# In even pairs of the last stage, ScalarE's exponentials ahead of its copy of the turned probabilities

### What is the reference?

```python
def _mha(q, k, v, Wq, bq, Wk, bk, Wv, bv, Wo, bo):
    ...
    scores = jnp.einsum('bqhd,bkhd->bhqk', qh, kh) / jnp.asarray(np.sqrt(dh), q.dtype)
    attn = jax.nn.softmax(scores, axis=-1)
    out = jnp.einsum('bhqk,bkhd->bqhd', attn, vh).reshape(Bq, Lq, Dm)
    return out @ Wo + bo
...
# x: 32 sequences x 128 tokens x 256; o: 32 x 16 slots x 256
out = _mha(x, o, o, c_Wq, c_bq, c_Wk, c_bk, c_Wv, c_bv, c_Wo, c_bo)
...
x = x + jnp.tanh(g_ffn[1]) * out
```

### What does the change do?

In even rounds ScalarE takes the exponentials of pair i first and then copies the turned probabilities of pair i - 1. In odd rounds the order stays. Nothing else changes; both instructions and their waits are the same.

```diff
+                def exponential(i):
+                    act.wait_ge(s_v.sem, s_v.at(i, "sub"))
+                    v = csc[:, i % 2].rearrange("p b d -> p (b d)")
+                    nc.scalar.activation(v, v, ACT.Exp).then_inc(e_a.sem, 1)
+
                 for i in range(N + 1):
...
+                    if i % 2 == 0:
+                        exponential(i)
                     if ok(i - 1):
                         act.wait_ge(t_p.sem, t_p.at(i - 1, "pT"))
                         before(act, o_p.sem, o_p.at(i - 3, "o"))
                         nc.scalar.copy(cpT[:, (i - 1) % 2].rearrange("p c t -> p (c t)"), ps[2][:, :]).then_inc(t_a.sem, 1)
-                    if ok(i):
-                        act.wait_ge(s_v.sem, s_v.at(i, "sub"))
-                        v = csc[:, i % 2].rearrange("p b d -> p (b d)")
-                        nc.scalar.activation(v, v, ACT.Exp).then_inc(e_a.sem, 1)
+                    if i % 2 == 1:
+                        exponential(i)
```

### What does the profiler show before the change?

How to read it: one execution, slowest core, us unless ns; L and a number is a source line. 1 busy time by engine, 2 the same in 40 slices (tenths; PEclk the granted TensorE clock), 3 DMA queues, 4 the chain that set the end, 5 groups by cost and what they waited for, 6 DMA issues and landing times.

```text
span 1300.0 us, 38189 instructions
## 1 busy us (share of the span) xinstructions
PE 1263.5 (97%) x14749; PEld 1129.6 (87%) x14749; DVE 879.6 (68%) x2366; ACT 798.6 (61%) x1741; POOL 746.0 (57%) x833
## 2 busy tenths in 40 slices
PE   9999999998999999999999998999999999999898
PEld 8888898886999999999999977889999998655476
DVE  5778888876665565556555037999999997321387
ACT  5666777664777777778775446666666665322454
POOL 2678888764777877787775044566666653100131
PEclk9999999999999999999999999999999999999999
DMA  6675555642777767776776711631111112599812
GB/s 219 239 246 180 193 195 173 208 164 93 263 227 236 218 212 226 225 224 216 229 234 229 312 50 46 225 114 52 51 51 55 51 51 79 204 427 426 331 59 74
DMA packets 103891, 237.51 MB, mean 183 GB/s; under 512 B 8992, under 2 KB 86176, under 8 KB 91296
## 3 DMA queue, kind: packets, MB, share of 16 engines
q1 hardware_dynamic: 97568, 218.29, 49.1%
q0 software_dynamic: 6144, 16.79, 4.0%
HBM read 174.22 MB, written 60.82 MB: 181 GB/s over the span
## 4 chain that ended last, share of the span: by engine, by line
PE 88%; DVE 5%; DMA 3%; issue 2%; ACT 1%; POOL 0%; SPq 0%; ACTq 0%; PEldq 0%; DVEq 0%; POOLq 0%
PE ps L2173 13%; PE psT L2158 7%; PE ps L716 6%; PE psS L693 5%; PE ps L1101 5%; PE psT L702 4%; PE ps L1043 4%; PE ps L2158 3%; PE psS L2158 3%; PE ps L1026 2%; PE ps L1060 2%; PE ps L966 2%; PE psT L708 2%; DMA arena<-wset_dram 2%; PE ps L2414 2%; PE ps L727 2%
## 5 line engine op out<-in xcount | busy, mean ns | idle before, releaser
L2126 POOL TENSOR_TENSOR wb_lo<-arena,wb_hi 128x2048 fp32r<-128x2048 f32 x64 | 296.8, 4638 | 93.3 <-ACT wb_hi L2249 93.3
L2173 PE MATMUL ps<-wb_hi,hT_hi 128*128 128x256 f32 x528 | 152.3, 288 | 0.4 <-DVE hT_lo L2304 0.4
L702 PE MATMUL psT<-arena 32*128 32x128 f32 x2048 | 148.5, 283 | 0.4 <-ACT arena L1278 0.4
L2173 PE MATMUL ps<-wb_lo,hT_hi 128*128 128x256 f32 x528 | 147.8, 280 | 0.0
L2173 PE MATMUL ps<-wb_hi,hT_lo 128*128 128x256 f32 x528 | 147.6, 280 | 0.0
L693 PE MATMUL psS<-arena 32*128 32x256 f32 x1024 | 138.2, 387 | 0.8 <-ACT arena L1357 0.4
L2249 ACT CAST wb_hi<-arena 128x1024 fp32r<-128x1024 f32 x128 | 130.7, 1045 | 13.4 <-DMA arena<-w_dram 13.4
L702 PEld LDWEIGHTS psT<-arena 32*128 32x128 f32 x2048 | 124.1, 186 | 1.1 <-issue 0.6
L1724 POOL TENSOR_TENSOR arena<-arena,eps_sb 128x1 f32<-128x1 f32 x94 | 23.6, 252 | 146.8 <-DVE arena L1595 106.5
L2314 DVE TENSOR_TENSOR arena<-ps,arena 128x512 f32<-128x512 f32 (+1 forms) x39 | 25.4, 651 | 115.0 <-PE ps L2173 74.6
L693 PEld LDWEIGHTS psS<-arena 32*128 32x128 f32 x1024 | 92.4, 185 | 11.6 <-issue 6.1
(11 more groups left out here) (528 smaller groups left out, 3871.8 us busy)
## 6 DMA issues: line engine op xcount, KB each, us to landing
arena<-wset_dram SPq DMA_DIRECT2D x24, 2048.0 KB, 15.0
xs_rows<-arena SPq DMA_DIRECT2D x33, 1024.0 KB, 5.9
arena<-w_dram SPq DMA_DIRECT2D x32, 1028.0 KB, 5.9
arena<-w_dram SPq DMA_DIRECT2D x32, 1024.0 KB, 5.9
arena<-w_dram SPq DMA_DIRECT2D x7, 2052.0 KB, 12.9
w_sb<-xs_rows SPq DMA_DIRECT2D x33, 256.0 KB, 2.8
xs_rows<-arena SPq DMA_DIRECT2D x33, 256.0 KB, 5.6
arena<-ctxT_dram SPq DMA_DIRECT2D x63, 128.0 KB, 3.3
```

What stands on the lines that cost most here:

```text
L702: nc.tensor.matmul(psT[:, b, j * P:(j + 1) * P], kbd_[p, (k - 1) % NK, c, par, :], qT[p, (k - 1) % 3, c, :], start=j == 0, stop=False, ski ...
L2126: nc.gpsimd.tensor_tensor(wb_lo[:, u % 2, part], wb_raw[:, u % 2, part], wb_hi[:, u % 2, part], ALU.subtract).then_inc(w_g.sem, 1)
L2173: last = nc.tensor.matmul(ps[5][:, t * D:(t + 1) * D], hp[:, f, t * P:(t + 1) * P], wp[:, f, :], start=f == 0 and t == 0 and n == 0, stop= ...
```

### What were the times without the change?

| | us |
|---|---|
| median of 3 runs | 1302.65 (1301.74 to 1304.87) |
| the profiled execution's own time | 1301.76 |
| its span | 1300.0 |
| last stage, two pairs | 8.46 |
| busy in 1260 to 1270: PE, DVE, ACT, POOL | 9.61, 8.86, 5.46, 3.08 |

### Faster or slower?

Change in run time: -0.38%.

The changed kernel takes 1296.62 us (median of 15 runs, 1294.55 to 1300.78); the kernel before, measured with it, 1301.40 us (median of 15 runs, 1298.02 to 1306.71). The ratio is 0.9962 with a 95% interval of 0.9953 to 0.9972: 0.38% faster, 3.6 to 6.1 us.

A forecast was written before the change was run, and what follows sets the result against it. TensorE was taken to bound the last stage. Seven even pairs at 0.17 to 0.3 us (1.2 to 2.1 us) plus a tail of 0.2 to 0.6 us gave near 1.9 us: 1300.8 us, range 1299.0 to 1302.9 us.

The forecast's parts named there:

- The main cause: Last stage, even pairs: exponentials ahead of the copy bring VectorE's normalisation some 0.77 us sooner, ending TensorE's wait before the transposes.
- what the wait costs TensorE: Before an even pair's transposes in the last stage: TensorE idles 0.39 us for VectorE's normalisation, all of which vanishes.
- what the later copy costs: Even rounds: the copy ends 0.2 us later, the output product's weight load waits that long; TensorE's net gain 0.17 to 0.3 us.
- The tail: Behind the last even pair's exponentials, where the chain runs through VectorE: another 0.2 to 0.6 us can be gained.
- The stated ceiling of 3.5 us: Most the mechanism could give in the last stage: 7 x 0.39 plus 0.77 us, under 0.3%; chance of more than 0.3% faster 0.08.
- The other side: ScalarE holds the ready copy for a late subtraction; output products and transposes slip some 0.4 us a pair, time near 1305.5 us.

### Why was the prediction wrong: the way was right, the size too small?

The forecast was 1300.8 us with a range of 1299.0 to 1302.9 us, from a gain of 1.9 us; measured were 1296.62 us and a gain of 4.8 us.

**The main cause, as forecast in kind.** In every even round of the last stage TensorE's transposes waited for VectorE's normalisation, because ScalarE, in program order, took the exponentials 0.82 us after VectorE had delivered their input, behind a copy. With the exponentials in front, two pairs take 7.96 instead of 8.46 us, and the stage 3.53 us less. The same swap in odd rounds alone took 1300.61 against 1300.59 us; the swap in four even rounds alone shortened the stage by 1.91 us; leaving out VectorE's reciprocal in even rounds instead, with GpSimd's multiplications of the keys cut to one slot of 16 so that they don't stand in the way, shortened two pairs from 8.44 to 8.12 us with the old order on ScalarE.

**The step that failed: what the wait costs TensorE.** The forecast took it to be the 0.39 us of idle time that the trace names. Rows of the kernel before said more:

```profile
1243.02 1.99 PE L2697 MATMUL ps<-arena 128*128 128x256 f32 x8
1244.85 0.60 PE L2678 MATMUL psT<-const,arena 128*128 128x128 f32 x4
...
1246.18 1.94 PE L2697 MATMUL ps<-arena 128*128 128x256 f32 x8
...
1248.51 0.42 PEld L2678 LDWEIGHTS psT<-const,arena 128*128 128x128 f32 x4 [0.79 <-DVE arena L2777]
1248.51 0.66 PE L2678 MATMUL psT<-const,arena 128*128 128x128 f32 x4 [0.39 <-DVE arena L2777]
```

In an odd round, without a wait, the transposes start 1.83 us after the output product (1243.02 to 1244.85); in an even round 2.33 us after it (1246.18 to 1248.51). The wait costs 0.50 us, between the 0.39 us named before the matmuls and the 0.79 us before their weight loads. The idle time is counted from the modelled end of the last matmul, and the product's 1.94 us of busy time reaches 0.11 us beyond the point at which the next matmul could have started. The changed kernel has 1.83 us in both rounds (1239.83 to 1241.66, 1243.05 to 1244.88). The Trainium skill (Perfetto Trace Analysis, Identifying the Most-Contended Engine) calls TensorE's matmul busy share a poor measure of how close it is to its limit, because matmuls are pipelined; this trace agrees that it misleads, with 9.61 us of 10 busy where 0.50 us of each 8.46 could still be had. By the same section of the Trainium skill pipelined instructions look smaller in the trace; here the busy time comes out too large, 1.94 us where 1.83 us would do.

**The second step that failed: what the later copy costs.** With the exponentials in front, ScalarE copies the turned probabilities later, and the output product was to wait for it, 0.2 us a round, nearing 0.1 once the odd rounds run ahead. In the first even round the weight load did wait 0.20 us for the copy, and those two pairs took 8.13 us. From then on the subtraction ends 0.20 us after the start of the transposes instead of 0.30 us, and the output product starts 1.39 us behind the transposes instead of 1.33: 0.06 us. The copy itself ends 0.11 us later against the transposes (1.34 instead of 1.23 us behind their start). The forecast passed this on in full, because the weight load had followed the copy's end by 0.05 us; but no wait of the kernel before names the copy there, and the output product came 0.89 us behind the scores, which is what those take in the chain of waits (1249.17, 0.89 us). Another 0.05 us comes back in the odd round, where the scores follow the transposes after 0.44 instead of 0.49 us, since those start no longer behind a wait. The sum for a settled round is 0.50 - 0.06 + 0.05 = 0.49 us, measured 0.50.

**The sum.** From the first to the last transposes of an even pair the change gives 59.20 - 55.87 = 3.33 us, forecast 1.2 to 2.1. The tail behind them gives 6.98 - 6.79 = 0.19 us, just under the forecast 0.2 to 0.6. The stated ceiling of 3.5 us, by which a gain of over 0.3% was all but ruled out, is where the stage ended.

**The rest of the miss.** The forecast started from 1302.65 us, the median of three runs, where fifteen gave 1301.40: 1.3 us. And 4.8 us less 3.5 us leaves about 1.3 us outside the stage. The 3.6 us at the near end of the interval is 0.1 us more than the stage's 3.5. That the program as a whole brings it wasn't found: the changed text with ScalarE's order of before in every round that has a copy gave a ratio of 0.9995 (0.9982 to 1.0008), and the kernel with four even rounds changed is at most 2.3 us faster by its interval, of which the stage explains 1.9. The stages ahead do scatter by more than that: with identical instructions up to there, the first transposes start at 1231.60 before, at 1228.79 in the changed kernel, and between 1228.28 and 1233.92 in six others. What the 1.3 us are stays open; run-to-run scatter is the likely reading, and not shown. Part of the scatter goes with the granted clock of the whole execution: in a later series of 35 runs of the kernel before, the 23 at 1.00 had a median of 1299.99 us and all 35 one of 1300.59 us; of the changed kernel's 15 runs 12 were at 1.00, and for the 15 beside them it isn't on record.

**The other side.** The way to a slower kernel was that ScalarE holds the ready copy until a subtraction 0.6 us or more behind the transposes. It ended 0.2 us behind their start, so the copy started 0.13 us later against them than before.

### What carries over to other kernels?

The cost of a wait on TensorE is read from start to start: take the same pair of instructions once with and once without the wait, and subtract; the idle time named in front of a matmul came out too low here, 0.39 of 0.50 us. With the reciprocal left out and GpSimd's multiplications cut it was absent, although the transposes started 1.99 instead of 1.83 us behind the output product, so 0.16 us was lost. On an engine in program order, look in each variant of the round for which input of two neighbours is ready first; here that was the copy in odd rounds and the exponentials in even ones, so one fixed order was wrong for one of them. An instruction moved earlier meets other neighbours: check what runs beside its new place before the gain is booked.

### What did the runs show of the hardware?

VectorE's normalisation, with both operands in SBUF, is drawn out by GpSimd's multiplications of the keys, two products a round. With the reciprocal alone left out of even rounds it took 0.69 us where GpSimd had no work left, and 1.03 us when it started at 1246.87 while the second product ran (1245.87 to 1247.36 together). Moving it earlier by 0.3 us therefore gained nothing. The sum in the same rounds, one operand in SBUF, kept its 0.69 us. The changed kernel pays a part of this too, in its even rounds (2789 is GpSimd's products, 2773 the reciprocal, 2782 the normalisation):

```profile
1243.24 1.93 POOL L2789 TENSOR_TENSOR arena<-arena,const 128x256 f32<-128x256 f32 x2 [3.25 <-PE psS L2633]
1243.28 0.35 DVE L2773 RECIPROCAL arena<-arena 128x32 f32<-128x32 f32 x1
1243.67 0.88 DVE L2782 TENSOR_TENSOR arena<-arena 128x512 f32<-128x512 f32 x1
```

The normalisation takes 0.88 us and GpSimd's two products 1.93 instead of 1.49 us, which fits that each was held by the other in turn: the first product runs to 1244.00, and the normalisation ends 0.55 us behind it. It ends at 1244.55, and the transposes' weights load from 1244.67 on. Where that load did wait, it started 0.05 us behind the normalisation's end (1248.46 to 1248.51 before), so some 0.07 us are left before it waits again. The Trainium skill (SBUF — State Buffer, Who interferes with whom) states that a VectorE instruction with two SBUF inputs contends with a GpSimd instruction that reads SBUF, and that `tensor_reduce` doesn't on this chip; both agree with these rows. The Trainium skill (SBUF — State Buffer, SBUF: two separate sides) also calls the shared pair of ports an exclusive lock, held for the whole instruction, under which the other fully blocks. With the reciprocal left out the normalisation ends 0.54 us after GpSimd's product (1247.36 to 1247.90), which fits a normalisation held until then with the first 0.15 us of its 0.69 overlapped.
